# A streamed two-sided layer: the last group in 1 MB pieces with one head for both halves

## The edit

The last group lands in pieces of 1 MB (eight tiles of a half) down to the small ones at its end. Its second half no longer has a head of its own: the mixed results of both halves lie side by side, and one head of 256 rows runs after all products. The mix of the group ahead of it is run in two pairs of steps, after units 3 and 5, and the first half's mix in two pairs after units 13 and 15; the clips, the copy and the small layers of the group ahead move to later units. In the two groups of the loop, the last 2 MB slot is filled by two transfers of 1 MB, each with its own check and its own wait. The diff, without renamings and the general path:

```diff
-HT = 2 * T
-CUTS = (0, 16, 32, 40, 48, 56, 62, 67, 71, 74, 76, 78, 79, 80)
...
+CUTS = (0, 8, 16, 24, 32, 40, 48, 56, 62, 67, 71, 74, 76, 78, 79, 80)
 PIECES = list(zip(CUTS, CUTS[1:]))
...
-HEAD_AT = ((4, 6, 8), (3, 5, 7))
-MIX_AFTER = (3, 1)
-CLIP_AFTER = ((6, 8), (4, 6, 8))
-CHECKED_FIRST = 6
-CHECKS = CHECKED_FIRST + (FULL - 1) * SLOTS + len(PIECES)
...
+HEAD_AT = (6, 9, 12)
+CLIP_AFTER = (9, 11, 17)
+MIX_AFTER = (3, 5)
+HALF_MIX_AFTER = (13, 15)
...
+PART_CUTS = (0, 8, 16, 24, 32, 36, 40)
+PARTS = list(zip(PART_CUTS, PART_CUTS[1:]))
+CHECKS = len(FIRST) + (FULL - 1) * len(PARTS) + len(PIECES)
...
         def _(sp):
-            def slot_free(r, c):
-                sp.wait_ge(converted, UNITS * (r - 1) + SLOT_UNITS * (c + 1))
-                sp.wait_ge(checked, CHECKED_FIRST - SLOTS + SLOTS * (r - 1) + c + 1)
+            def tiles_free(r, end):
+
+                sp.wait_ge(converted, UNITS * (r - 1) + -(-end // UT))
+                if r == 1:
+                    sp.wait_ge(checked, sum(a < end for a, _ in FIRST))
+                else:
...
-                for c in range(SLOTS):
-                    slot_free(r, c)
-                    sp.dma_start(x_full[:, c], x_main[r, :, T * c:T * c + T]).then_inc(x_landed[c], 16)
-            held = -1
+                for c, (a, b) in enumerate(PARTS):
+                    tiles_free(r, b)
+                    sp.dma_start(x_ring[:, GC * a:GC * b],
+                                 x_main[r, :, a:b].rearrange("p t n -> p (t n)")).then_inc(x_landed[c], 16)
             for k, (a, b) in enumerate(PIECES):
-                if (b - 1) // HT > held:
-                    held = (b - 1) // HT
-                    slot_free(FULL, held)
+                tiles_free(FULL, -(-b // 2))
                 sp.dma_start(x_ring[:, HC * a:HC * b],
                              x_last[:, HC * a:HC * b]).then_inc(piece_landed[k], 16)
 
...
 
             for j, (a, b, _) in enumerate(HALF_UNITS):
                 h = a // TILES
                 multiply(half_bank(h), UNITS * FULL + j, j % BUFFERS, a - h * TILES, b - a, HC, b % TILES == 0)
-                if j - h * FIRST_HALF in HEAD_AT[h]:
-                    i = HEAD_AT[h].index(j - h * FIRST_HALF)
-                    add_bias(i, (GR, HR)[h])
-                    layer(i, FULL - 1 + h, (GR, HR)[h])
-            last = STREAMS - 1
-            pe.wait_ge(y_ready, last)
+                if j in HEAD_AT:
+                    add_bias(HEAD_AT.index(j))
+                    layer(HEAD_AT.index(j), FULL - 1, FULL)
+            pe.wait_ge(y_ready, FULL)
             for i in range(3):
-                add_bias(i, HR)
-            layer(0, last, HR)
+                add_bias(i)
+            layer(0, FULL, MIXES)
             pe.wait_ge(low_maxed, 1)
             nc.tensor.matmul(low_total, low_max[:, :], ones_col[:, :], start=True, stop=True).then_inc(low_totalled, 1)
-            layer(1, last, HR)
-            layer(2, last, HR)
+            layer(1, FULL, MIXES)
...
-                        dve.wait_ge(x_landed[u // SLOT_UNITS], 16 * r)
+                    if UT * u in PART_CUTS:
+                        dve.wait_ge(x_landed[PART_CUTS.index(UT * u)], 16 * r)
                     convert(UNITS * r + u, u % BUFFERS, UNIT * u, UNIT * (u + 1))
...
+            g = FULL - 1
             for j, (a, b, k) in enumerate(HALF_UNITS):
...
                 dve.wait_ge(piece_landed[k], 16)
                 convert(UNITS * FULL + j, j % BUFFERS, HC * a, HC * b)
-                if i == MIX_AFTER[h]:
...
+                if j in MIX_AFTER:
+                    if j == MIX_AFTER[0]:
+                        dve.wait_ge(unit_used, UNITS * FULL)
+                    for i in range(2):
+                        mix(2 * MIX_AFTER.index(j) + i, g, ft[:, g], g * GR, GR)
+                if j in HALF_MIX_AFTER:
+                    if j == HALF_MIX_AFTER[0]:
+                        dve.wait_ge(unit_used, UNITS * FULL + FIRST_HALF)
+                    for i in range(2):
+                        mix(2 * HALF_MIX_AFTER.index(j) + i, FULL, half_bank(0), FULL * GR, HR)
+                if j == CLIP_AFTER[0]:
+                    clip_l1(g)
+                if j == CLIP_AFTER[1]:
+                    clip_l2(g)
+                if j == CLIP_AFTER[2]:
+                    copy_y(g, g)
             dve.wait_ge(unit_used, UNITS * FULL + len(HALF_UNITS))
-            for m in range(4):
-                mix(m, s, half_bank(1), row, HR)
+            for i in range(4):
+                mix(i, FULL + 1, half_bank(1), FULL * GR + HR, HR, HR)
             dve.wait_ge(checked, CHECKS)
             nc.vector.tensor_reduce(low_max[:, :], low_sums[:, :], AX_X, ALU.max).then_inc(low_maxed, 1)
```

More of the change, by code:

```diff
@@ L40 @@
 UNITS = TILES // UT
-SLOT_UNITS = T // UT
 BUFFERS = 5
@@ L44 @@
 WT = 4
-STREAMS = FULL + 2
-HT = 2 * T
-CUTS = (0, 16, 32, 40, 48, 56, 62, 67, 71, 74, 76, 78, 79, 80)
+MIXES = FULL + 2
+CUTS = (0, 8, 16, 24, 32, 40, 48, 56, 62, 67, 71, 74, 76, 78, 79, 80)
 PIECES = list(zip(CUTS, CUTS[1:]))
@@ L111, in build @@
         ones_col = sb("ones_col", [P, 1])
-        ones_row = sb("ones_row", [1, GR])
+        ones_row = sb("ones_row", [1, GR // Q])
         redo = sb("redo", [1, 1], I32)
@@ L122, in build @@
         y_sb = sb("y_sb", [Q, ROWS // Q])
-        ft = ctx.enter_context(nc.psum_tensor("ft", [P, STREAMS, GC], F32))
+        ft = ctx.enter_context(nc.psum_tensor("ft", [P, MIXES, GC], F32))
         bc = ctx.enter_context(nc.psum_tensor("bc", [P, 3, 512], F32))
@@ L129, in build, with head_sums @@
         head_bias = [bias_sb[:, 0:P], bias_sb[:, P:2 * P], bias_sb[:, 2 * P:2 * P + Q]]
-        def head_sums(i, n):
-            return bc[0:(P, P, Q)[i], i, 0:n // Q]
+        def head_sums(i):
+            return bc[0:(P, P, Q)[i], i, 0:GR // Q]
         def half_bank(h):
             return ft[:, FULL + h, 0:HC]
-        x_landed = [sem(f"x_landed{c}") for c in range(SLOTS)]
+        x_landed = [sem(f"x_landed{c}") for c in range(len(PARTS))]
         first_landed = [sem(f"first_landed{k}") for k in range(len(FIRST))]
@@ L172, in _ @@
         def _(sp):
-            def slot_free(r, c):
-                sp.wait_ge(converted, UNITS * (r - 1) + SLOT_UNITS * (c + 1))
-                sp.wait_ge(checked, CHECKED_FIRST - SLOTS + SLOTS * (r - 1) + c + 1)
+            def tiles_free(r, end):
[3 more added lines that the diff above has]
+                else:
+                    sp.wait_ge(checked, len(FIRST) + len(PARTS) * (r - 2) + sum(a < end for a, _ in PARTS))
             for k, (a, b) in enumerate(FIRST):
@@ L183, in _ @@
             for r in range(1, FULL):
-                for c in range(SLOTS):
-                    slot_free(r, c)
-                    sp.dma_start(x_full[:, c], x_main[r, :, T * c:T * c + T]).then_inc(x_landed[c], 16)
-            held = -1
+                for c, (a, b) in enumerate(PARTS):
+                    tiles_free(r, b)
+                    sp.dma_start(x_ring[:, GC * a:GC * b],
+                                 x_main[r, :, a:b].rearrange("p t n -> p (t n)")).then_inc(x_landed[c], 16)
             for k, (a, b) in enumerate(PIECES):
-                if (b - 1) // HT > held:
-                    held = (b - 1) // HT
-                    slot_free(FULL, held)
+                tiles_free(FULL, -(-b // 2))
                 sp.dma_start(x_ring[:, HC * a:HC * b],
                              x_last[:, HC * a:HC * b]).then_inc(piece_landed[k], 16)
-            sp.wait_ge(y_ready, STREAMS)
+            sp.wait_ge(y_ready, GROUPS)
             sp.dma_start(out, y_sb[:, :]).then_inc(out_stored, 16)
@@ L216, in _ @@
                                      halves[:, h, T * c:T * c + T]).then_inc(again_landed[c], 16)
-                sp.wait_ge(y_ready, STREAMS + GROUPS)
+                sp.wait_ge(y_ready, 2 * GROUPS)
                 sp.dma_start(out, y_sb[:, :]).then_inc(out_stored, 16)
@@ L255, in _ @@
             with act.Fori(1, FULL) as r:
-                for c in range(SLOTS):
-                    i = SLOTS * (r - 1) + CHECKED_FIRST + c
+                for c, (a, b) in enumerate(PARTS):
+                    i = len(PARTS) * (r - 1) + len(FIRST) + c
                     act.wait_ge(x_landed[c], 16 * r)
-                    act.wait_ge(checked, i - min(c, 1))
-                    sum_low(c % 2, T * GC * c, T * GC * (c + 1), low_sums[:, bass.ds(i, 1)])
+                    act.wait_ge(checked, i - 1)
+                    sum_low(c % 2, GC * a, GC * b, low_sums[:, bass.ds(i, 1)])
             for k, (a, b) in enumerate(PIECES):
@@ L263, in _ @@
                 act.wait_ge(piece_landed[k], 16)
-                act.wait_ge(checked, i - min(k, 1))
+                act.wait_ge(checked, i - 1)
                 sum_low(k % 2, HC * a, HC * b, low_sums[:, i:i + 1])
@@ L281, in begin_sums, with add_bias, layer @@
                 nc.tensor.matmul(bank, small_sb[rows, WR_AT:WR_AT + L1], xr_sb[rows, a:b], start=True, stop=False)
[L283 to L289, removed]
```

(91 more changed lines are left out.)

## The computation

```
w = w_in @ W_ft + b_ft                      # 1024 x 5128 by 5128 x 128
b = b_in @ W_ft + b_ft
l0 = us * concat([w, b]) + them * concat([b, w])
l0 = clip(l0, 0, 1)
l1 = clip(l0 @ W1 + b1, 0, 1)               # 256 -> 32
l2 = clip(l1 @ W2 + b2, 0, 1)               # 32 -> 32
y = l2 @ Wo + bo                            # 32 -> 1
```

## Where the time went without the edit

| what | before |
|---|---|
| time, median of 3 runs | 123.57 us (123.24 to 123.77) |
| profiled execution, its own time | 123.22 us |
| its span in the profile | 121.4 us |
| TensorE's granted clock, mean, as a share of full speed | 0.99 |
| TensorE matmuls busy | 94.7 us (78%) |
| VectorE busy | 77.4 us (64%) |
| ScalarE busy | 77.2 us (64%) |
| bytes read from HBM | 44.75 MB, 369 GB/s over the span |
| chain that ended last, by engine | DMA 66%, TensorE 16%, VectorE 7%, issue 7% |

### Its profile

One profiled execution on the slowest core, in us unless ns is written; L12 is line 12 of the kernel. 1 busy time (PEld: TensorE's weight loads), 2 busy tenths in 40 slices (PEclk: granted clock), 3 DMA queues, 4 the chain that ended last, 5 costly groups with the idle time before them and its releaser, 6 DMA issues.

```text
span 121.4 us, 1596 instructions
## 1 busy us (share of the span) xinstructions
PE 94.7 (78%) x542; PEld 71.6 (59%) x542; DVE 77.4 (64%) x154; ACT 77.2 (64%) x59; POOL 4.7 (4%) x15
## 2 busy tenths in 40 slices
PE   0005991888886987999996979999879799899951
PEld 0003760555544865676574756766759598888940
DVE  2444082999999987457265983572759756835551
ACT  0432062966967749687695796976967899995000
POOL 1410600000000000000000000000000000000000
PEclk9999999999999999999999999999999999999996
DMA  3999999999999999999999999999999999970000
GB/s 81 424 407 402 453 432 432 432 432 421 426 432 410 426 407 432 432 432 426 432 421 432 432 432 432 426 432 426 426 432 402 421 423 407 399 249 1 0 0 9
DMA packets 4691, 44.85 MB, mean 369 GB/s; under 512 B 550, under 2 KB 939, under 8 KB 1867
## 3 DMA queue, kind: packets, MB, share of 16 engines
q1 hardware_dynamic: 4472, 44.57, 87.5%
q10 hardware_dynamic: 212, 0.19, 0.7%
HBM read 44.75 MB, written 0.00 MB: 369 GB/s over the span
## 4 chain that ended last, share of the span: by engine, by line
DMA 66%; PE 16%; DVE 7%; issue 7%; SPq 2%; ACT 0%; ACTq 0%; DVEq 0%
DMA x_ring<-x_main 49%; DMA x_ring<-x_last 17%; PE ft L273 7%; PE ft L274 6%; DVE x_unit L378 3%; PE bc L284 1%; PE bc L299 1%; SPq L181 1%; PE bc L295 1%; DVE mixed L398 1%; DVE by_us L393 1%; SPq L180 1%; DVE by_them L395 1%; DVE w_low L372 0%; PE bc L302 0%
## 5 line engine op out<-in xcount | busy, mean ns | idle before, releaser
L248 ACT ACTIVATE low_copy<-x_ring 128x4096 uint8<-128x4096 uint16 (+7 forms) x29 | 74.1, 2555 | 29.8 <-DMA x_ring<-x_main 27.3
L273 PE MATMUL ft<-x_unit,w_high 128*128 128x512 f32 (+1 forms) x200 | 71.2, 371 | 12.6 <-DVE x_unit L378 12.4
L274 PE MATMUL ft<-x_unit,w_low 128*128 128x512 f32 (+1 forms) x200 | 67.5, 352 | 0.0
L378 DVE CAST x_unit<-x_ring 128x1024 fp32r<-128x1024 f32 (+3 forms) x84 | 51.0, 662 | 21.0 <-DMA x_ring<-x_main 18.7
L273 PEld LDWEIGHTS ft<-x_unit,w_high 128*128 128x128 f32 x200 | 38.4, 192 | 26.8 <-DVE x_unit L378 9.2
L274 PEld LDWEIGHTS ft<-x_unit,w_low 128*128 128x128 f32 x200 | 38.5, 193 | 4.2
L281 PE MATMUL ft<-xr_sb,small_sb 9*128 9x512 f32 (+1 forms) x10 | 2.1, 947 | 10.3 <-DMA xr_sb<-x_rem 10.3
L281 PEld LDWEIGHTS ft<-xr_sb,small_sb 9*128 9x128 f32 x10 | 1.2, 311 | 10.5 <-issue 10.3
L372 DVE TENSOR_TENSOR w_low<-w_sb,w_cut 128x512 fp32r<-128x512 f32 x10 | 6.8, 685 | 0.0
L368 DVE TENSOR_SCALAR w_cut<-w_sb 128x512 uint32<-128x512 uint32 x10 | 4.2, 421 | 3.0 <-DMA w_sb<-w_main 3.0
L248 ACT ACTIVATION_READ_ACCUMULATOR low_copy<-x_ring 128x1 f32 (+1 forms) x29 | 5.4, 187 | 0.0
(11 more groups left out here) (22 smaller groups left out, 15.2 us busy)
## 6 DMA issues: line engine op xcount, KB each, us to landing
x_ring<-x_main SPq DMA_DIRECT2D x14, 2048.0 KB, 20.7
x_ring<-x_last SPq DMA_DIRECT2D x2, 2048.0 KB, 20.5
x_ring<-x_last SPq DMA_DIRECT2D x3, 1024.0 KB, 18.5
x_ring<-x_main SPq DMA_DIRECT2D x2, 1024.0 KB, 10.0
w_sb<-w_main SPq DMA_DIRECT2D x1, 2048.0 KB, 11.5
x_ring<-x_last SPq DMA_DIRECT2D x1, 768.0 KB, 20.0
x_ring<-x_last SPq DMA_DIRECT2D x1, 640.0 KB, 17.1
w_sb<-w_main SPq DMA_DIRECT2D x1, 512.0 KB, 3.9
```

The lines of the kernel that those rows point to most:

```text
L248: nc.scalar.activation(low_copy[:, buf, 0:b - a], low, ACT.Copy, accum_out=place).then_inc(checked, 1)
L273: nc.tensor.matmul(bank, w_high[:, w0 + t], x[:, t], start=False, stop=False)
L274: mm = nc.tensor.matmul(bank, w_low[:, w0 + t], x[:, t], start=False, stop=stop and t == tiles - 1)
L378: nc.vector.tensor_copy(x_unit[:, buf, 0:b - a], x_ring[:, a:b]).then_inc(converted, 1)
```

## On the chip

The edit saved 3.1% of the run time.

The changed kernel takes 119.75 us (119.53 to 120.05) beside 123.67 us for the kernel before: a ratio of 0.9691, interval 0.9672 to 0.971, or 3.9 us less. The prediction of 119.0 us was 0.75 us too low; the time lies in its range.

What follows compares the result with a forecast made beforehand. Transfers feeding the last group, and TensorE falling behind them, were taken as the bounds. 102.16 + 0.63 + 7.87 = 110.7, with waits 111.2, against 115.96; 4.76 - 0.2, or 4.5 us saved, gave 119.0 us, range 117.8 to 120.8.

Steps and rivals of the forecast that it cites:

- TensorE lagged behind the transfers: In the last group before the change, TensorE was said to end over 5 us behind the data.
- TensorE is level with the data at tiles 48 to 56: In the last group, TensorE was expected to have caught up with the transfers when this piece lands at 102.16.
- The landing of that piece: Transfer of tiles 48 to 56 of the last group, put at 102.16, its time in the kernel before.
- The sum: Last group: 102.16 + 0.63 conversion + 7.87 for 32 tiles, with waits 111.2, against 115.96; less 0.2, 4.5 us saved.
- The 0.5 us for short waits on late pieces: Allowance for TensorE waiting on late pieces near the end of the last group, raising 110.7 to 111.2.
- TensorE starts the last group about 2.4 us earlier: At the last group's start, a first piece of half the size should land 2.4 us earlier, and TensorE start with it.
- splitting the mixes helps: In the last group, splitting the mix that holds up TensorE's units was named among the gains, without its own size.
- the tail grows by 0.2 us: From VectorE's last mix to the last copy's end: 3.43 us, growing about 0.2 as the shared head has twice the columns.
- the granted clock might fall in the pauses: Counter-case: TensorE's clock drops between smaller pieces, last 32 tiles take twice 7.9 us, near 126 us; little weight, slower 0.04.

## Afterwards

### Why the prediction was right, and where it missed

The main cause of the 3.9 us: TensorE's work from the last pause that it can't avoid to its last product got shorter, by eight tiles and by the first half's head, and that list of work is what sets the end. The tail, from the beginning of VectorE's last mix to the end of its last copy, gave 0.27 us of it back. The traces give the account. Before, TensorE resumes at 95.18 us with tile 16 of the 80 half-width tiles of the last group, when its second piece has landed and the mix of the group ahead is over, and ends at 115.76; after, it resumes at 96.02 with tile 24 and ends at 111.84.

| from the resumption to the last product, us | before | after |
|---|---|---|
| tiles of one half, 0.24 us each | 64: 15.36 | 56: 13.44 |
| three layers of the group ahead's head | 2.03 | 2.01 |
| three layers of the first half's head | 1.78 | none |
| pause for the first half's mix | 0.49 | none |
| rest (slower first matmuls behind breaks) | 0.92 | 0.37 |
| sum | 20.58 | 15.82 |

The lines of the layers and of the pause are the breaks between the end of one tile and the start of the next. The list is 4.76 us shorter and begins 0.84 us later: 3.92 us, and 3.65 with the longer tail, beside 3.57 between the two profiled executions and 3.92 between the medians. Runs bear out both parts. With the 2 MB pieces put back the kernel took 121.34 us, 1.9 us more by its ratio. With only the 1 MB pieces added to the kernel before, it took 122.21 us, 1.5 us less than before and 2.3 us more than the changed kernel by the ratios (0.988 and 0.9691). The first half's layers and the pause for its mix take 2.27 us (1.78 + 0.49), the tail gives 0.27 back, and the mixes in two pairs, which that kernel lacks too, are worth about 0.4. The shared head was not put into the kernel before by itself, so its share is what the other runs leave.

Which pause comes last depends on VectorE too. Where the mix of the group ahead ran in one stretch, with 1 MB pieces, TensorE's last pause was at tile 16 (94.25 us with everything else as in the changed kernel), and tile 24 followed without one.

- **That TensorE lagged behind the transfers, and the transfers not behind TensorE,** was right. VectorE's last mix, which waits for TensorE's last product, began at 112.04 instead of 115.96, with the stream no faster (418 GB/s before and 426 after from 88 to 92 us, 423 and 420 from 96 to 100).
- **That TensorE is level with the data at tiles 48 to 56, so that the end follows from that landing,** was right in size and partly luck. The piece is there at 102.72, and its first matmul runs at 103.57, where the conversion (0.63 us) alone would allow 103.35. But TensorE did not wait for it: tile 48 follows tile 47 at once. The last piece that it waited for is that of tiles 24 to 31, taken at 95.28, and the work behind that one happens to reach tile 48 within 0.22 us of its data.
- **The landing of that piece was taken as 102.16, as before, and measured 102.72.** This is the term that missed most: 0.56 of the 0.64 us between the forecast end of the products (111.2) and the real one (111.84). It isn't the size of the pieces: the stream was already 0.32 us later at 80.15 us, and from the slot before the last one to this piece it took 22.33 us before, 22.57 after and 22.19 to 22.32 in the six other kernels run. Nor does it go with the split last slot: over the traces of all eight kernels ScalarE's check of that piece begins between 102.16 and 102.84, the kernel before is the earliest, and the two others with an undivided last slot have 102.34 and 102.59. With one trace of each, what moves the stream stays open.
- **The sum set the end of the products (111.2) against the beginning of the last mix before (115.96).** That mix begins 0.20 us behind the last product, before (115.76) and after (111.84), so the saving at that point was put 0.20 us too high.
- **The 0.5 us for short waits on late pieces** was the right amount for the wrong reason. No such wait came; the group ahead's last layer fell into this stretch and took 0.49 us.
- **That TensorE starts the last group about 2.4 us earlier** was wrong: 88.92 instead of 90.28, 1.36 us. VectorE took the first piece 2.0 us earlier, but TensorE was still at the group ahead until 88.9. It wasn't worth anything either: with the last slot of each group in one transfer again, TensorE started at 89.55 and the kernel took 119.45 us, a ratio of 0.9692, as the changed kernel. TensorE waits for tiles 24 to 31 in both.
- **That splitting the mixes helps** was named as a part of the gain and is hardly one: with both mixes in one stretch each the kernel took 119.86 us (ratio 0.9724, interval 0.9702 to 0.9746, beside 0.9672 to 0.971 for the changed kernel), some 0.4 us more, which the intervals hardly tell from nothing.
- **That the tail grows by 0.2 us** was about right: 3.70 us beside 3.43, 0.27 us, and 3.69 to 3.80 in the four other kernels with the shared head.
- **That the granted clock might fall in the pauses** did not happen: it is 1.00 in every 4 us from 88 to 112 us, with pauses of 0.32 and 0.59 us in them. In this execution it was at its lower level, 0.50, from 68 to 71 us, in the group ahead, after TensorE had waited 1.79 us, until 66.32, for a 2 MB slot.

The Trainium skill's "Perfetto Trace Analysis", section DMA Optimizations, says that splitting DMAs may let some of them start sooner, and that where the DMA engines are generally idle the whole task may then complete sooner. Here they were not idle (a share of 1.03 and 1.01 from 88 to 92 and from 96 to 100 us), and splitting still brought 1.5 to 1.9 us; by the account above that is because TensorE and not the stream was behind.

One arrangement was far worse than was expected of it. With a head of its own for the first half and the head of the group ahead moved forward, the kernel took 123.06 us, nearly the time before. VectorE waited for the group ahead's last layer, copied, and went straight into the 1.5 us mix; TensorE used up what was converted and stood 1.36 us; the first half's layers broke its products for another 1.77 us. With the same early head but the shared head kept and the mix two units behind the copy, the kernel took 119.79 us. How the 3.3 us between the two divide is read from the trace and not shown by a run.

### What to carry to other kernels

Find the last point at which the bottleneck engine truly has to wait for data, and add up everything that it still has to do from there: that sum sets the end, and what is won ahead of the point is waited away at it. Shorten the sum by making the awaited piece smaller, so that less work lies behind it, and by taking small dependent layers out of it, even if they then run once, wider, in the tail (0.27 us longer here, for 2.3 us off the path). Where two engines wait for each other in order, it looks wise to keep a converted unit or two between a copy that waits and a long side task; here that is read from a trace and was not tried alone.

### What the runs showed of the hardware

Pieces of 1 MB stream as fast as pieces of 2 MB when many are queued: 426 GB/s from 88 to 92 us with 1 MB pieces in the changed kernel, 418 with 2 MB pieces in the kernel before. The Trainium skill's "DMA: Bandwidth & Descriptors", section Bandwidth, has 341 GB/s for a transfer of 1 MB and 425 for one of 16 MB, issued from GpSimd; here, issued from SyncE 18.8 us (the median) ahead of their landing, the 1 MB transfers show no such loss.

Small layers are dear between products: the three of the first half, 32 columns wide, with their bias products broke the stream for 0.71, 0.67 and 0.40 us, where a tile of two products of 256 columns takes 0.24. Doubling their columns cost little in turn: the whole tail, three layers with their clips and the copy, grew by 0.27 us.
